# Carrying the q, k and v biases in channel 0 of the normalised rows, with the key weights negated

**Profile.** One profiled execution on the slowest core, in us unless ns is written; L12 is line 12 of the kernel. 1 busy time (PEld: TensorE's weight loads), 2 busy tenths in 40 slices (PEclk: granted clock), 3 DMA queues, 4 the chain that ended last, 5 costly groups with the idle time before them and its releaser, 6 DMA issues.

```text
span 189.3 us, 3862 instructions
## 1 busy us (share of the span) xinstructions
PE 168.3 (89%) x1078; PEld 147.2 (78%) x1078; DVE 158.6 (84%) x511; ACT 103.5 (55%) x217; POOL 95.8 (51%) x237
## 2 busy tenths in 40 slices
PE   0589989999999999999999999999999998970593
PEld 0158878889989898879888988989898987960592
DVE  2899999768999879986998699879993897499793
ACT  0721661467716991679356953696269728861140
POOL 4061753472186707680677248643865145099120
PEclk9999999999999999999999999999999999996589
DMA  4788345501000400041002300040002000000205
GB/s 156 188 245 334 113 131 197 164 12 61 0 2 0 160 10 0 0 134 32 0 0 82 84 0 0 5 161 0 0 0 111 2 0 0 3 0 0 111 0 222
DMA packets 6601, 12.86 MB, mean 68 GB/s; under 512 B 1576, under 2 KB 2744, under 8 KB 6592
## 3 DMA queue, kind: packets, MB, share of 16 engines
q1 hardware_dynamic: 6592, 12.76, 20.2%
HBM read 8.56 MB, written 4.19 MB: 67 GB/s over the span
## 4 chain that ended last, share of the span: by engine, by line
PE 36%; POOL 24%; issue 21%; DVE 10%; POOLq 2%; DMA 2%; ACT 1%; SPq 1%; DVEq 0%; ACTq 0%
PE bank L265 6%; PE bank L266 6%; PE bank L267 6%; POOL h_lo L1022 5%; POOL x_all L1017 5%; PE bank L383 3%; POOL newt L999 3%; POOL newt L995 3%; POOL newt L997 3%; PE bank L371 3%; POOL rstd L1001 3%; PE bank L439 2%; DMA wqv_raw<-in_L_cond_Wq 2%; PE bank L354 2%; PE bank L362 2%
## 5 line engine op out<-in xcount | busy, mean ns | idle before, releaser
L995 POOL TENSOR_TENSOR newt<-rstd 128x4 f32<-128x4 f32 x42 | 8.9, 212 | 38.3 <-DVE rstd L533 36.2
L877 ACT ACTIVATE k_exp<-k_exp,k_bias 128x512 f32<-128x512 f32 x16 | 11.4, 716 | 29.7 <-DVE k_bias L605 29.7
L265 PE MATMUL bank<-wqv_hi,xT_hi 128*128 128x512 f32 x64 | 25.5, 399 | 0.0
L267 PE MATMUL bank<-wqv_hi,xT_lo 128*128 128x512 f32 x64 | 25.2, 394 | 0.0
L266 PE MATMUL bank<-wqv_lo,xT_hi 128*128 128x512 f32 x64 | 25.2, 394 | 0.0
L1017 POOL TENSOR_TENSOR x_all<-x_all,bo_all 128x1024 f32 (+1 forms) x8 | 19.1, 2386 | 4.4 <-DVE xhat L583 2.3
L610 DVE TENSOR_REDUCE q_max<-bank 128x8 f32<-128x256 f32 x32 | 13.5, 420 | 8.1 <-PE bank L271 7.4
L889 ACT ACTIVATE y_sb<-y_sb,y_bias,rstd 128x256 f32<-128x256 f32 x28 | 14.5, 591 | 9.5 <-POOL y_bias L1012 9.5
L1022 POOL TENSOR_TENSOR h_lo<-h_full,h_hi 128x512 fp32r<-128x512 f32 x12 | 15.3, 1294 | 7.2 <-ACT h_hi L912 7.2
L383 PE MATMUL bank<-att,qT 128*128 128x132 f32 x128 | 15.9, 277 | 0.5 <-DVE att L628 0.5
L371 PE MATMUL bank<-v_sb,k_sb 128*128 128x128 f32 x128 | 15.7, 276 | 0.0
(11 more groups left out here) (135 smaller groups left out, 482.9 us busy)
## 6 DMA issues: line engine op xcount, KB each, us to landing
x_all<-in_x SPq DMA_DIRECT2D x7, 512.0 KB, 3.3
out<-x_all SPq DMA_DIRECT2D x7, 512.0 KB, 2.8
mask_raw<-in_mask_BxSx_fk SPq DMA_DIRECT2D x8, 256.0 KB, 3.5
w_emb<-in_L_cond_W_emb SPq DMA_DIRECT2D x1, 1024.0 KB, 8.7
x_all<-in_x SPq DMA_DIRECT2D x2, 256.0 KB, 2.7
out<-x_all SPq DMA_DIRECT2D x2, 256.0 KB, 2.1
wk_raw<-in_L_cond_Wk SPq DMA_DIRECT2D x1, 256.0 KB, 3.2
wqv_raw<-in_L_cond_Wq SPq DMA_DIRECT2D x1, 256.0 KB, 3.5
```

The costliest lines, as they stand in the source:

```text
L265: nc.tensor.matmul(out_ap, lhsT=s_hi, rhs=m_hi, start=c == 0, stop=False)
L267: ins = nc.tensor.matmul(out_ap, lhsT=s_lo, rhs=m_hi, start=False, stop=c == C - 1 and last is None)
L995: nc.gpsimd.tensor_tensor(work[:], rstd[:], rstd[:], ALU.mult).then_inc(step_sem, 1)
```

**Starting point.**

| what | before |
|---|---|
| time, median of 3 runs | 193.79 us (192.74 to 194.44) |
| span of the profiled execution | 189.3 us (its own time is not listed apart from the runs above) |
| granted TensorE clock, mean | 0.971 of full |
| TensorE matmul busy | 168.3 us (89%), 1078 instructions |
| VectorE busy | 158.6 us (84%), 511 |
| ScalarE busy | 103.5 us (55%), 217 |
| GpSimd busy | 95.8 us (51%), 237 |
| bias matmuls of q and v (L271) | 32, first at 17.9 us, last at 158.8 us |
| key-bias arithmetic (L601 and L605) | 8 of each, mean 847 ns and 162 ns |

**Task.**

```python
xn = _ln(x, ln_w, ln_b)                                  # over the 256 channels
q = softmax((xn @ Wq + bq).reshape(b, t, h, dh), axis=-1)
k = xn @ Wk + bk + (1.0 - src_mask) * -1000000.0
k = softmax(k.reshape(b, t, h, dh), axis=1)              # over the tokens
v = ((xn @ Wv + bv) * src_mask).reshape(b, t, h, dh)
att = einsum('bnhd,bnhl->bhdl', k, v)
y = einsum('bnhd,bhdl->bnhl', q, att).reshape(b, t, d)
scale, shift = split((silu(emb) @ W_emb + b_emb)[:, None, :], 2, axis=2)
hh = _ln(y, ln2_w, ln2_b) * (1.0 + scale) + shift
return x + silu(hh) @ W_out + b_out
```

**Modification.** A normalised row, before `ln_w` and `ln_b`, sums to zero over its 256 channels, so its channel 0 is minus the sum of the others. The changed kernel takes row 0 of the scaled weights off every row, keeps a constant 1 in channel 0 of `xhat`, and puts the combined bias into row 0 of the weights. The key weights, and the mask that is added to the keys, are negated, so that the minimum which the masked pass finds is used directly as the bias of an exponential with scale -1. The 32 bias matmuls and the two small operations between mask and exponential go away; at the start there are broadcast loads of the first weight rows, and passes that build `wk_full` and `wqv_full` before the split.

```diff
@@ loads
             load_vectors(early_vectors, early_rows, early_in)
+            sp.dma_start(first_ln_w[:], ln_w[0:1].rearrange("(a d) -> a d", a=1).broadcast_to([P, 1])).then_inc(first_in, 16)
             sp.dma_start(wk_raw[:], Wk.rearrange("(c p) n -> p c n", p=P)).then_inc(wk_in, 16)
+            sp.dma_start(first_k[:], Wk[0:1, :].broadcast_to([P, D])).then_inc(first_in, 16)
+            sp.dma_start(bk_in[:], bk.rearrange("(a d) -> a d", a=1)).then_inc(bias_rows_in, 16)
             sp.dma_start(wqv_raw[:, :, 0:D], Wq.rearrange("(c p) n -> p c n", p=P)).then_inc(wq_in, 16)
             sp.dma_start(wqv_raw[:, :, D:2 * D], Wv.rearrange("(c p) n -> p c n", p=P)).then_inc(wv_in, 16)
+            sp.dma_start(first_qv[:, 0:D], Wq[0:1, :].broadcast_to([P, D])).then_inc(first_in, 16)
+            sp.dma_start(first_qv[:, D:2 * D], Wv[0:1, :].broadcast_to([P, D])).then_inc(first_in, 16)
@@ TensorE
                 split_product(bank[QV_BANKS[t]][:, :],
                               lambda c: (xT_hi[:, c, tokens(t)], xT_lo[:, c, tokens(t)]),
-                              lambda c: (wqv_hi[:, c, :], wqv_lo[:, c, :]),
-                              last=(ones[:], bqv_parts[:]), before=await_bias if first and t == 0 else None).then_inc(qv_mm, 1)
+                              lambda c: (wqv_hi[:, c, :], wqv_lo[:, c, :])).then_inc(qv_mm, 1)
...
+            def k_bias_row():
                 pe.wait_ge(wk_in, 16)
+                for c in range(C):
+                    ins = nc.tensor.matmul(bank[K_BIAS_BANK][0:1, 0:D], lhsT=ln_b_col[:, c:c + 1], rhs=wk_raw[:, c, :],
+                                           start=c == 0, stop=c == C - 1)
+                ins.then_inc(k_bias_mm, 1)
...
             pe.wait_ge(cols_ready, 1)
-            bias_row()
+            k_bias_row()
             first_transpose_x()
             pe.wait_ge(w_lo_ready, 1)
             first_project_k_hi()
-            bias_columns()
+            qv_bias_row()
             transpose_late()
             first_project_k_lo()
             pe.wait_ge(w_lo_ready, 2)
@@ VectorE
-                    nc.vector.tensor_scalar(xhat[:, t, :], x_all[:, bass.ds(n, 1), t, :].rearrange("p a d -> p (a d)"),
+                    nc.vector.tensor_scalar(xhat[:, t, 1:D], x_all[:, bass.ds(n, 1), t, 1:D].rearrange("p a d -> p (a d)"),
...
-                                               mask_add[:].rearrange("p t s -> p (t s)"), 1.0, LOWEST,
-                                               ALU.add, ALU.max, k_max[:, c:c + 1]).then_inc(k_masked, 1)
...
+                                               mask_add[:].rearrange("p t s -> p (t s)"), 1.0, HIGHEST,
+                                               ALU.add, ALU.min, k_low[:, c:c + 1]).then_inc(k_masked, 1)
...
+            def full_wk():
+                dve.wait_ge(first_ready, 1)
+                dve.wait_ge(wk_in, 16)
+                for c in range(C):
+                    ins = nc.vector.scalar_tensor_tensor(out=wk_full[:, c, :], in0=wk_raw[:, c, :], scalar=minus_ln_w[:, c:c + 1],
+                                                         in1=first_k[:], op0=ALU.mult, op1=ALU.add)
+                ins.then_inc(w_full_ready, 1)
+                dve.wait_ge(k_bias_mm, 1)
+                dve.wait_ge(bias_rows_in, 48)
+                dve.wait_ge(w_full_ready, 1)
+                nc.vector.scalar_tensor_tensor(out=wk_full[0:1, 0, :], in0=bank[K_BIAS_BANK][0:1, 0:D], scalar=-1.0, in1=bk_in[:],
+                                               op0=ALU.mult, op1=ALU.subtract).then_inc(w_full_ready, 1)
+
+            def full_wqv():
+                dve.wait_ge(first_ready, 2)
+                dve.wait_ge(wq_in, 16)
+                dve.wait_ge(wv_in, 16)
+                for c in range(C):
+                    ins = nc.vector.scalar_tensor_tensor(out=wqv_full[:, c, :], in0=wqv_raw[:, c, :], scalar=ln_w_col[:, c:c + 1],
+                                                         in1=first_qv[:], op0=ALU.mult, op1=ALU.subtract)
+                ins.then_inc(w_full_ready, 1)
+                dve.wait_ge(qv_bias_mm, 1)
+                dve.wait_ge(w_full_ready, 3)
+                nc.vector.tensor_tensor(wqv_full[0:1, 0, :], bank[QV_BIAS_BANK][0:1, :], bqv_in[:], ALU.add).then_inc(w_full_ready, 1)
...
+                nc.vector.tensor_tensor(lo[:], full[:], hi[:].bitcast(F32), ALU.subtract).then_inc(w_lo_ready, 1)
...
                 y_stage[1]()
-                shift_k(i + 1)
                 y_stage[2]()
-                bias_k(i + 1)
                 y_stage[3]()
...
+            dve.wait_ge(cols_ready, C)
+            full_wk()
+            dve.wait_ge(xhat_first, 1)
             normalise_x(0)
-            rest_of_scaled(wk_lo, wk_raw, wk_hi, 1)
-            query_value_bias()
+            rest_of_weights(wk_lo, wk_full, wk_hi, 1)
             silu_cond()
             rest_of_xT(0)
-            rest_of_scaled(wqv_lo, wqv_raw, wqv_hi, 2)
+            full_wqv()
+            rest_of_weights(wqv_lo, wqv_full, wqv_hi, 2)
             copy_late_cols()
-            key_bias()
             x_statistics(1)
@@ ScalarE
-                act.wait_ge(k_bias_ready, n + 1)
...
+                act.wait_ge(k_masked, n * C + C)
...
+                    nc.scalar.activation(k_exp[:, c, :], k_exp[:, c, :], ACT.Exp, scale=-1.0, bias=k_low[:, c:c + 1],
...
-            act.wait_ge(cols_ready, 1)
-            for arrived, raw, hi in (((wk_in,), wk_raw, wk_hi), ((wq_in, wv_in), wqv_raw, wqv_hi)):
-                for weights_in in arrived:
-                    act.wait_ge(weights_in, 16)
-                for c in range(C):
-                    ins = nc.scalar.activation(hi[:, c, :], raw[:, c, :], ACT.Copy, scale=ln_w_col[:, c:c + 1])
-                ins.then_inc(w_hi_ready, 1)
+            act.wait_ge(first_in, 16 * 4)
+            nc.scalar.activation(first_k[:], first_k[:], ACT.Copy, scale=first_ln_w[:]).then_inc(first_ready, 1)
+            nc.scalar.activation(first_qv[:], first_qv[:], ACT.Copy, scale=first_ln_w[:]).then_inc(first_ready, 1)
+            act.wait_ge(w_full_ready, 2)
+            nc.scalar.activation(wk_hi[:], wk_full[:], ACT.Copy).then_inc(w_hi_ready, 1)
             act.wait_ge(cond_in, 16)
             nc.scalar.activation(cond_tanh[:], cond_sb[:], ACT.Tanh, scale=0.5).then_inc(cond_tanh_ready, 1)
             split_hi_x(0)
+            act.wait_ge(w_full_ready, 4)
+            nc.scalar.activation(wqv_hi[:], wqv_full[:], ACT.Copy).then_inc(w_hi_ready, 1)
```

More of the change, by code:

```diff
@@ L33 @@
 MASKED = -1000000.0
-LOWEST = -3.0e38
+HIGHEST = 3.0e38
 RSQRT_MAGIC = 0x5F3759DF
@@ L77, in block @@
         O_BANKS_LAST = [2, 3, 4, 0]
-        COLS_BANK, LATE_COLS_BANK, BIAS_COL_BANK, BIAS_ROW_BANK = 0, 3, 7, 6
+        COLS_BANK, LATE_COLS_BANK, K_BIAS_BANK, QV_BIAS_BANK = 0, 3, 7, 6
         EMB_BANK = 7
@@ L83, in block @@
         head_block = sb("head_block", [P, HC, DH])
-        ones = sb("ones", [P, P], F32R)
         wk_raw = sb("wk_raw", [P, C, D])
@@ L90, in block @@
         wo_hi, wo_lo = sb("wo_hi", [P, C, D], F32R), sb("wo_lo", [P, C, D], F32R)
-        early_vectors = [("ln_w", ln_w, C), ("ln_b", ln_b, C), ("bk", bk, C)]
+        early_vectors = [("ln_w", ln_w, C), ("ln_b", ln_b, C)]
         late_vectors = [("ln2_w", ln2_w, C), ("ln2_b", ln2_b, C), ("b_emb", b_emb, ME)]
@@ L102, in block @@
                 at += rows
-        ln_w_col, ln_b_col, bk_in, ln2_w_col, ln2_b_col, b_emb_col = (
-            col[name] for name in ("ln_w", "ln_b", "bk", "ln2_w", "ln2_b", "b_emb"))
+        ln_w_col, ln_b_col, ln2_w_col, ln2_b_col, b_emb_col = (
+            col[name] for name in ("ln_w", "ln_b", "ln2_w", "ln2_b", "b_emb"))
         cond_T = late_cols[:, 0:KE * B].rearrange("p (k b) -> p k b", k=KE)
[L106 to L109, removed]
+        bk_in, bqv_in = sb("bk_in", [1, D]), sb("bqv_in", [1, 2 * D])
+        minus_ln_w, first_ln_w = sb("minus_ln_w", [P, C]), sb("first_ln_w", [P, 1])
+        first_k, first_qv = sb("first_k", [P, D]), sb("first_qv", [P, 2 * D])
+        wk_full, wqv_full = sb("wk_full", [P, C, D]), sb("wqv_full", [P, C, 2 * D])
         bo_all = sb("bo_all", [P, D])
@@ L128, in block @@
         k_exp = sb("k_exp", [P, C, S])
-        k_max, k_shift, k_bias, k_sum, k_rsum = (sb("k_max", [P, C]), sb("k_shift", [P, C]), sb("k_bias", [P, C]),
-                                                 sb("k_sum", [P, C]), sb("k_rsum", [P, C]))
+        k_low, k_sum, k_rsum = sb("k_low", [P, C]), sb("k_sum", [P, C]), sb("k_rsum", [P, C])
         k_sb, v_sb = sb("k_sb", [P, T, D]), sb("v_sb", [P, T, D])
@@ L153, in block @@
         w_hi_ready, w_lo_ready, newton_step = sem("w_hi_ready"), sem("w_lo_ready"), sem("newton_step")
-        bias_col_mm, bias_row_mm, bias_step, bias_ready = (
-            sem("bias_col_mm"), sem("bias_row_mm"), sem("bias_step"), sem("bias_ready"))
+        k_bias_mm, qv_bias_mm, first_in, first_ready, w_full_ready = (
```

(49 more changed lines are left out.)

**Outcome.** New time over old: 1.0143, so slower.

The changed kernel takes 196.01 us (median of 4 runs, 195.34 to 196.43) beside 193.26 us for the kernel before on the same chip: ratio 1.0143, 95% interval 1.0083 to 1.0203. It is slower by about 2.75 us.

What follows compares the result with a forecast made beforehand. The prediction held that serial preparation bounds the start and a GpSimd, ScalarE and VectorE loop the middle steps: 193.8 + 6.5 (start) - 1.8 (middle steps) - 1.8 (first and last step) = 196.7 us, range 192.3 to 199.5.

Steps and rivals of the forecast that it cites:

- The strongest rival: Steps: the loop has unseen slack, TensorE sets the pace, all 7.4 us return; 192.9 us. No own chance; within 1% 0.27.
- The loop that holds no bias matmul: Steps: TensorE already waits 0.27 us for the normalised y, which hangs on GpSimd's Newton steps, ScalarE and VectorE.
- the 0.27 us wait: Steps, before the change: TensorE's wait for the normalised y, taken as a sign that the loop holds it.
- Six middle steps win about 0.3 us each: Middle steps: GpSimd's second Newton run starts without its 0.38 us idle, as no key shift delays the seed; 1.8 us.
- What the first and the last steps win: First and last step, where TensorE leads: removed bias matmuls win 0.9 us each, 1.8 us in all.
- 6.5 us late: Start: first q/v matmul near 23 us instead of 16.55 us, through late loads, bias row and q/v weights in series.
- The 1.28 us table load of ScalarE: Start: it comes only after ScalarE's wait for four loads, ahead of the scaled first rows and `wk_full`.
- VectorE's normalising of x: Start: the normalised x comes only behind `wk_full`, about 2 us later than before.
- The estimate of 9 us for the last rows: Start: ScalarE waits for four loads, the last two queued behind Wv, until about 9 us.
- The base of the sum: Whole kernel: 193.8 us before the change, to which the start's loss is added and the steps' wins subtracted.

**Why the prediction was right, and where its terms were not.**

The main cause of the measured 2.75 us is the start: the first q/v matmul, which every later step hangs on, begins at 23.97 us in the changed kernel's profile and at 16.55 us in the profile before, because work that had run side by side stands in series, beginning with a wait for the first rows of the q and v weights, which land at 9.4 us. With that one wait split, so that the key weights wait for their own first row alone, the changed kernel took 193.82 us, ratio 1.0026 (0.9989 to 1.0064) to the kernel before. The steps give something back, but little: with the 32 bias matmuls left out and nothing else changed the kernel before took 191.13 us beside 193.74 us, ratio 0.9887 (0.9806 to 0.9968).

- **The direction and the time, 196.7 us forecast, 196.01 us measured: right,** though the closeness is in part luck (last point). The strongest rival, that TensorE sets the pace and all 7.4 us come back, would have shown as 185.9 us for the kernel without bias matmuls; it took 191.13 us.
- **The loop that holds no bias matmul: right, and shown.** The forecast was that a middle step hangs on GpSimd's Newton steps, ScalarE and VectorE, and not on TensorE. A middle step lasts 19.88 us before, 19.87 us without the bias matmuls and 19.76 us after the change. With two Newton steps in place of three, which shortens GpSimd's part of the loop and no matmul, it lasts 19.20 us before and 18.15 us after: the same change is worth 1.05 us a step once the loop is out of the way. With three, the freed TensorE time turns into waits, 0.64 us for VectorE's addition to the output and 0.38 us for the normalised y. The prediction took the 0.27 us wait before the change for all that the loop cost TensorE; with two Newton steps that stretch of the step is 0.67 us shorter.
- **"Six middle steps win about 0.3 us each": wrong, about 0.1 us each was found.** The step that failed is that the seed, the first guess of the Newton run, would come earlier once the 1.26 us key shift is gone. Before, the key shift ran from 75.49 us to 76.75 us, just past the end of GpSimd's low part of h at 76.73 us. After, the next operation, `bits`, ran from 81.64 to 82.81 us, just past that end at 82.77 us. The same pair stands in the next two steps of each profile. So VectorE was not slow at the key shift: it reads as held until GpSimd was done, and the hold passed to the operation behind it; GpSimd's idle time fell from 0.38 us to 0.31 us only. No run took this hold away in a step. The Trainium skill, SBUF — State Buffer, section "Who interferes with whom", describes such a hold: a VectorE instruction with two SBUF inputs contends with a GpSimd instruction that reads SBUF, one in a two-port mode with any GpSimd instruction, and the one that comes second is blocked until the other is done. The trace agrees, with 1.26 us before and 1.17 us after; `bits` has one input, so it falls under the rule only in a two-port mode, which no row shows.
- **What the first and the last steps win: 1.8 us forecast, 2.0 us found in the profiles** (0.5 and 0.8 us in the first two steps, 0.6 us at the end). The forecast gave 0.9 us each to the first and the last step.
- **"6.5 us late" at the start: 7.4 us between the two profiles.** This is how much later the first q/v matmul begins. Three pieces were misread. The 1.28 us table load of ScalarE is not on the path: it ran at 0.73 us, ahead of the wait for the loads. VectorE's normalising of x began 3.7 us later and not about 2 (11.41 against 7.72 us); the transposes of x began only 1.7 us later (11.85 against 10.16 us), since before the change they had stood behind TensorE's bias row. And TensorE ran the first key matmuls at half speed, 3.75 us for eight where the chain before shows 2.10 us, after 3.4 us idle; with the bias row of q and v moved into that idle stretch they ran 0.23 us apart again. The estimate of 9 us for the last rows held (9.4 us).
- **The base of the sum: a term that the prediction lacked.** It took the start from one profile and the time from the median of runs. That profile is of a quick execution: its span of 189.3 us lies below the 190.3 to 193.2 us of 19 timed later. With GpSimd's first addition of the output bias held back behind VectorE, the kernel before took 191.88 us, 1.8 us below its median. So against the typical start the change loses less than 7.4 us. The forecast's 2.9 us came out near the measured 2.75 us partly because errors cancel: what the steps give back was sized 1.2 us too high, the start between the profiles 0.9 us too low, and the 1.8 us that the kernel before mostly loses in its own start were not seen.

What stays open: the runs took single pieces out of the start (1.24 us for putting the bias row of q and v into TensorE's idle stretch, 2.2 us for the wait), not all together, so how much of the serial weight passes on VectorE and ScalarE would remain was not measured.

**What to carry to other kernels.**

Work taken off the engine with the highest busy share is worth nothing while a loop through the other engines takes equally long; shorten the loop first, and the same change pays (0.12 us a step became 1.05 us). An idle time listed in a trace can understate what a wait costs: 0.27 us stood there, and 0.67 us came back. One-time preparation is paid in full when it stands ahead of the first step, so give each load its own semaphore and put what the first step needs ahead of what it doesn't. Check the span of the profile against the spread of timed runs before building a sum on its rows.

**What the runs showed of the hardware that was not expected.**

- TensorE after an idle stretch: matmuls of 512 columns ran 0.43 us apart, at 1.2 GHz, after 3.42 us idle (changed kernel), after 2.31 us (first key row on a semaphore of its own) and, from 22.2 us on, after 4.00 us (bias row early, granted clock 0.67 in 21.2 to 24.0 us). They ran 0.23 us apart, the higher level, after 0.67 us idle (bias row early, first key matmuls) and after 1.59 us (changed kernel, first q/v matmuls). The length of one stretch does not settle it: without the bias matmuls the first q/v matmuls ran 0.43 us apart behind idle stretches of 0.50 and 0.73 us. Filling one idle stretch opened another, and 1.6 of the 2.34 us won were lost to the clock. The Trainium skill, TensorE: Matmul & The Clock Gate, Part 1, says that the throttled clock is the default and that activity releases it; these spacings agree in that each slow stretch has idle time ahead of it. In the changed kernel's first 24 us the granted clock reads 1.00 although the key matmuls are 0.43 us apart: there the spacing tells the clock and the column does not.
- At a granted clock of 1.00 the 512-column matmuls of the changed kernel are 0.228 us apart in the steps, those of the kernel before, with its bias matmuls or without, 0.233 us. No run shows the cause.
- A one-partition VectorE operation of 0.68 us took 2.75 us (11.96 to 14.71 us) beside GpSimd's 2.44 us addition that had begun 0.23 us earlier (kernel without bias matmuls). In the profile before, that addition waited for its load of 128 KB until 12.57 us, and the VectorE operation, done by then, took its 0.68 us. One wait that orders them took 1.8 us off the median.
